# Attention and a mixture of experts in one kernel: query groups of 256, maxima ahead of low parts

**Profile.** How to read it: one execution, slowest core, us unless ns; L and a number is a source line. 1 busy time by engine, 2 the same in 40 slices (tenths; PEclk the granted TensorE clock), 3 DMA queues, 4 the chain that set the end, 5 groups by cost and what they waited for, 6 DMA issues and landing times.

```text
span 264.5 us, 4573 instructions
## 1 busy us (share of the span) xinstructions
PE 233.3 (88%) x1590; PEld 211.6 (80%) x1590; DVE 147.9 (56%) x340; ACT 119.0 (45%) x275; POOL 142.2 (54%) x163
## 2 busy tenths in 40 slices
PE   8898695978898888979999999999999489888994
PEld 8797594766686666779999999999988278788993
DVE  5945756277517867353545454545576535785462
ACT  1644240240264444733454545454477426546461
POOL 4029005888888810014666665656068888888300
PEclk9999898999999999999999999999999959999999
DMA  6799700111111021001222222222111113112011
GB/s 198 310 309 332 196 2 30 41 40 42 40 40 41 30 72 30 0 10 32 74 68 74 68 72 72 71 71 61 36 36 42 46 45 71 40 42 69 22 40 41
DMA packets 23047, 19.53 MB, mean 74 GB/s; under 512 B 3280, under 2 KB 19696, under 8 KB 22768
## 3 DMA queue, kind: packets, MB, share of 16 engines
q1 hardware_dynamic: 20000, 14.71, 18.5%
q0 software_dynamic: 2048, 4.20, 5.8%
q10 hardware_dynamic: 976, 0.33, 0.5%
HBM read 10.97 MB, written 8.26 MB: 73 GB/s over the span
## 4 chain that ended last, share of the span: by engine, by line
PE 67%; DVE 12%; POOL 6%; ACT 5%; issue 5%; DMA 3%; ACTq 1%; POOLq 0%; DVEq 0%
PE ps L1037 13%; PE ps L1023 13%; DVE part_max L598 7%; PE ps L848 5%; POOL wtab L380 5%; PE ps L789 4%; PE ps L791 4%; PE ps L790 4%; PE ps L910 3%; PE ps L797 3%; PE ps L923 3%; PE ps L919 3%; PE ps L920 3%; DMA w_raw<-in_L_attn_w_proj_dram 2%; ACT pf L455 2%
## 5 line engine op out<-in xcount | busy, mean ns | idle before, releaser
L343 POOL COPY wst<-wtab 128x1156 f32 x39 | 45.0, 1153 | 51.3 <-DVE y_sb L735 51.2
L608 DVE TENSOR_TENSOR pl<-pf,ph 128x512 fp32r<-128x512 f32 x48 | 35.2, 733 | 34.4 <-ACT pf L455 33.4
L455 ACT ACTIVATE pf<-ps 128x512 f32<-128x512 f32 x64 | 38.0, 594 | 28.9 <-PE ps L791 21.7
L454 ACT ACTIVATE ph<-ps 128x512 fp32r<-128x512 f32 x48 | 28.7, 599 | 38.6 <-PE ps L791 35.7
L598 DVE TENSOR_REDUCE part_max<-ps 128x1 f32<-128x1024 f32 x32 | 38.8, 1219 | 10.9 <-PE ps L848 8.6
L353 POOL DMA_INDIRECT slots_in<-hl,slots x32 | 32.8, 1024 | 21.8 <-DVE slots L674 14.8
L1037 PE MATMUL ps<-wst,mid 128*128 128x128 f32 x312 | 41.3, 275 | 0.9 <-DVE x_sb L625 0.9
L380 POOL DMA_INDIRECT wtab<-slots_out,slots x32 | 33.0, 1031 | 16.1 <-DMA slots_out<-y_sb 8.4
L1023 PE MATMUL ps<-xgT,wst 128*128 128x128 f32 x312 | 41.3, 275 | 0.0
L727 DVE TENSOR_SCALAR mid<-ps,wst 128x128 f32<-128x128 f32 x78 | 23.7, 346 | 28.9 <-PE ps L1023 28.9
L1037 PEld LDWEIGHTS ps<-wst,mid 128*128 128x128 f32 x312 | 38.0, 192 | 1.1 <-issue 1.0
(11 more groups left out here) (145 smaller groups left out, 359.0 us busy)
## 6 DMA issues: line engine op xcount, KB each, us to landing
wtab<-in_L_ffn_W_dram SPq DMA_DIRECT2D x16, 256.0 KB, 6.2
xg<-slots_in SPq DMA_DIRECT2D x39, 64.0 KB, 2.0
slots_out<-y_sb SPq DMA_DIRECT2D x39, 64.0 KB, 1.5
slots_in<-wst SPq DMA_DIRECT2D x2, 1024.0 KB, 5.0
x_sb<-in_L_attn_x_dram SPq DMA_DIRECT2D x4, 256.0 KB, 4.9
out_dram<-x_sb SPq DMA_DIRECT2D x3, 256.0 KB
wtab<-in_L_ffn_b_dram SPq DMA_DIRECT2D x1, 512.0 KB, 7.4
slots_in<-hl,slots POOLq DMA_INDIRECT x32
```

The costliest lines, as they stand in the source:

```text
L343: pool.tensor_copy(wst[:, t % 4, :], wtab[:, bass.ds(experts[t], 1), :].rearrange("p a n -> p (a n)")).then_inc(Z["staged"], 1)
L455: act.activation(pf[:, i % 3, :], ps[:, st_bank(i), :], ACT.Exp).then_inc(Z["pf_done"], 1)
L608: dve.tensor_tensor(pl[:, i % 3, :], pf[:, i % 3, :], raw(ph[:, i % 3, :]), ALU.subtract).then_inc(Z["lo_done"], 1)
```

**Old kernel.**

| | before |
|---|---|
| median of 3 runs | 266.45 us (265.16 to 271.34) |
| profiled execution, its own time | 266.31 us |
| its span in the profile | 264.5 us |
| TensorE busy (matmuls) | 233.3 us, 88% |
| VectorE busy | 147.9 us, 56% |
| ScalarE busy | 119.0 us, 45% |
| GpSimd busy | 142.2 us, 54% |
| chain that ended last: TensorE, VectorE, GpSimd | 67%, 12%, 6% |

**Task.**

```python
xn = _layernorm(x)                        # x is 1 x 2048 x 128, float32
q, k, v = split(einsum('bse,he->bsh', xn, w_qkv), 3)
scores = einsum('bqh,bkh->bqk', q, k) * scale
out = einsum('bqk,bkh->bqh', softmax(scores), v)
att = einsum('bsh,eh->bse', out, w_proj) + b_proj
h = xn @ W_in + b_in                      # 8 experts, two per token
route = top-2 of softmax(h @ W_gate + b_gate), renormalised
mid = relu(einsum('nd,edh->neh', h, W1) + b1)     # 128 -> 512
eout = einsum('neh,ehd->ned', mid, W2) + b2       # 512 -> 128
ffn = einsum('ne,ned->nd', route, eout) @ W_out + b_out
return x + att + ffn
```

**Modification.** The groups become eight of 256 queries, four of them ahead of the experts (the same 1,024 queries as before), and those four are whole. So 16 steps of 512 columns and split probabilities ahead of the experts become 16 of twice 256 and whole; behind the experts 16 split steps of 512 become 16 of twice 256. Each group makes four pairs for the next. In the steps VectorE takes the maxima ahead of the low part. A second pair of one step stands behind that step's values. `prefix` is issued at step 1, not 3. The blocks of the experts' result are transposed one or two steps later, and the waits for their PSUM banks are counted from the step.

```diff
-    GROUPS = [(0, 256), (256, 256), (512, 512), (1024, 512), (1536, 256), (1792, 256)]
-    PRE = 3
-    WHOLE = 2
-
-    PAIR_STEP = [[4, 5, 5, 6], [1, 2, 2, 3, 3, 4, 4, 5], [1, 2, 4, 5, 7, 8, 10, 11], [1, 4, 7, 10], [1, 2, 3, 4], []]
+    GROUPS = [(256 * g, 256) for g in range(8)]
+    PRE = 4
+    WHOLE = 4
+
+    PAIR_STEP = [[4, 5, 5, 6]] + 6 * [[1, 2, 4, 5]] + [[]]
...
-    BLOCK_AT = {12: 0, 21: 1, 25: 2}
+    BLOCK_AT = {14: 0, 22: 1, 26: 2}
...
                 for k in range(STEPS[g]):
-                    if FIRST[g] + k >= PLAIN:
-                        low(FIRST[g] + k)
                     for m in pairs_at(g, k):
                         pair_max(g + 1, m)
                     if k == PAIR_STEP[g][-1]:
                         row_max(g + 1)
+                    if FIRST[g] + k >= PLAIN:
+                        low(FIRST[g] + k)
...
-                    low(i)
                     for m in pairs_at(g, k):
                         pair_max(g + 1, m)
                     if g + 1 < NG and k == PAIR_STEP[g][-1]:
                         row_max(g + 1)
+                    low(i)
...
-                for m in pairs_at(g, k):
-                    if m == 0:
-                        pe.wait_ge(Z["q_hi_ready"], g + 2)
-                    if g > PRE:
-                        pe.wait_ge(Z["moe_added"], 1)
-                    pair(g + 1, m)
+                for m in pairs_at(g, k)[:1]:
+                    step_pair(g, k, m)
+
+            def step_pair(g, k, m):
+
+                if m == 0:
+                    pe.wait_ge(Z["q_hi_ready"], g + 2)
+                blocks = sum(at < FIRST[g] + k - BASE_B for at in BLOCK_AT)
+                if g >= PRE and blocks > 0:
+                    pe.wait_ge(Z["moe_added"], blocks)
+                pair(g + 1, m)
...
-                    if g == 0 and k == 3:
+                    if g == 0 and k == 1:
                         prefix()
                     beside(g, k)
                     if i >= 2:
                         values(i - 2)
+                    for m in pairs_at(g, k)[1:]:
+                        step_pair(g, k, m)
...
-            def moe_transpose(b):
+            def moe_transpose(b, pairs):
                 pe.wait_ge(Z["c_ready"], TB * (b + 1))
-                if b == 0:
-                    pe.wait_ge(Z["max_read"], FIRST_PAIR[PRE + 2])
-                else:
-                    pe.wait_ge(Z["max_read"], FIRST_PAIR[NG])
+                pe.wait_ge(Z["max_read"], pairs)
...
                     if s in BLOCK_AT:
-                        moe_transpose(BLOCK_AT[s])
+                        moe_transpose(BLOCK_AT[s], FIRST_PAIR[g + 1] + sum(at <= k for at in PAIR_STEP[g]))
```

More of the change, by code:

```diff
@@ L1101, in _ @@
             values(LAST - 1)
-            moe_transpose(NR - 1)
+            moe_transpose(NR - 1, FIRST_PAIR[NG])
             for r in range(ROUNDS[NG - 1]):
```

**Forecast.** The prediction took TensorE, less its stalls, to bound the kernel. About -7 us ahead of the experts and -1.5 behind them led to 258 us, 253 to 264.5 in 8 of 10 cases.

**After the run.** New time over old: 0.9285, so faster.

The kernel after takes 246.69 us (median of 4 runs, 246.29 to 248.52) against 268.89 us for the kernel before in the runs beside it (265.16 to 271.36): ratio 0.9285, 95% interval 0.9218 to 0.9353.

What follows compares the result with a forecast made beforehand.

Steps and rivals of the forecast that it cites:

- "-10", the stalls ahead of the experts: Ahead of the experts: spreading pairs and taking maxima first leaves perhaps 2 of 11.8 us TensorE idle time, -10 us.
- four pairs moved away (-1.8): Four pairs of maxima matmuls move behind the experts at 0.46 us each: -1.8 us ahead, +1.8 us behind.
- +3.4 for the steps: Ahead of the experts: sixteen steps, as whole steps of 256 in place of split steps of 512, cost +3.4 us.
- +1 for two more group edges: Ahead of the experts: two more group edges cost about +1 us, an estimate; the same was charged behind them.
- -7: Ahead of the experts: the sum of stalls, moved pairs, steps and group edges, about -7 us.
- the standstill of 4.9 us and the half clock behind it (2.8): Behind the experts: later transposes of the first block's combined rows should mostly remove both losses, -7 us.
- +4 for added work: Behind the experts: moved pairs +1.8, sixteen steps +1.1 and two more group edges about +1 us.
- counted 1.5: Behind the experts: -7 against +4 gives -3 us, counted as -1.5 since the gather still paces VectorE's combining.
- The other side's argument: VectorE's gather wait holds the maxima, stall and half clock only move: about 271 us; chance of slower 0.07.

**Why the prediction was right in kind and too small in size.**

The prediction named 258 us, 253 to 264.5; the kernel took 246.7, below the range.

**The main cause.** TensorE used to stand still while VectorE read a pair of maxima, since the next pair needs the same two banks, and now it hardly does. Its recorded idle time ahead of pairs fell from 13.9 us to 2.2 over the whole span. Two things made it stand still. Pairs were too close: from one to the next 2.0 us pass (0.46 of matmuls, a read of 1.22 and the handovers), and crowding the pairs of three groups of the new kernel again, with no work added, cost 10.1 us. And the read stood behind a subtraction that waited for ScalarE: putting only the maxima first, in the old kernel, gained 7.7 us. That much is shown by kernels that differ in nothing else.

**How the gain divides.** Maxima first and blocks later, together in the old kernel: about 10 us (7.7 and 5.1 alone, with 2 to 3 in common). The early prefix, the second pair behind the values and the waits counted from the step: 2 to 2.6 more (256.4 to 253.8; by the spans 2.1). The groups of 256 with their spread pairs, whole probabilities included: 7.1 (253.8 to 246.7, from two sets of runs; by the spans 7.2).

**The step that failed: "-10", the stalls ahead of the experts.** The prediction took 11.8 us of waiting in front of pairs there and left 2 of it. With four pairs moved away (-1.8), +3.4 for the steps and +1 for two more group edges, its sum for this part was -7, and it came to -12.4. By the distances between the groups' ends, the first group lost 2.9 us. The second lost 7.5, of which 1.8 are the four pairs that moved and 5.7 the stall. The next 512 queries went from 34.4 to 31.9: with the maxima first alone their group took 29.2, so this is 5.1 of stall less a price of 2.7. In the new kernel with the old groups it took 31.0, which makes 3.4 and 0.9 of the same two. So the stalls, with the low clock behind them, came to 12 to 13.7 us and not 10, and the price to 0.9 to 2.7 and not 4.4. Two terms were mis-sized, and one was left out.

- The stall was taken from the idle time in front of the matmul records, 11.8 us. That field understates a stall. With pairs crowded a late pair showed 1.32 us of idle time and lengthened its group by 1.6, since a matmul's record runs 0.39 us while the next one may start 0.23 after it, and the pair after a stall takes 0.57 to the next matmul, not 0.46. In the second group the field showed 4.0 us, and 5.7 were lost. The weight loads of the same pairs had waited 15.8 us for the same reads in the same stretch, from 34 to 111 us of the kernel before:

```profile
L848 PEld LDWEIGHTS ps<-xnT_hi,q_hi 128*128 128x128 f32 x40 | 6.4, 193 | 16.1 <-DVE part_max L598 15.8
```

In the kernel after they waited 1.7 us ahead of the experts. That field fell by 14.1 us, where the matmuls' own fell by 10.7 (11.8 to 1.1) and 12 to 13.7 were won. The Trainium skill, "Perfetto Trace Analysis", section "Tensor Engine Instruction (MATMUL, LD_WEIGHTS)", says that the end of a matmul's record is estimated from its size, not observed. The records here agree: each runs 0.39 us with the next start 0.23 us after its own, so a stall is read from starts.
- The steps were charged +3.4. Of that, 2.2 were whole against split (16 times 0.14, which is 1.58 less 1.44). Putting split probabilities back into two groups made those two 0.8 us longer, not shorter (32.7 us against 31.9), so this part was no price: the split steps did not reach 1.44 ahead of the experts. The rest, two groups of 256 for one of 512, is small too. With the maxima first, the group of 512 took 29.2 to 31.0 us in three kernels, and two groups of 256 take 31.9, with the projections and the output rows of one more group in them.
- The clock was left out. From 30.4 to 50 us the granted clock was 0.83 before and 0.91 after. In the kernel before, a stretch of the first group ran at the lower of the two levels behind pairs that had waited (TensorE's timeline):

```profile
42.04 0.73 PE L848 MATMUL ps<-xnT_hi,q_hi 128*128 128x512 f32 x2 [1.47 <-DVE part_max L598]
44.09 1.17 PE L848 MATMUL ps<-xnT_hi,q_hi 128*128 128x512 f32 x2 [1.32 <-DVE part_max L598]
45.06 1.91 PE L910 MATMUL ps<-pf,xn 128*128 128x256 f32 x4
```

Four records that take 1.03 us elsewhere took 1.91. In the kernel after, two pairs of the first group still waited, but less, and the clock stayed at 1.00 behind them:

```profile
42.95 0.73 PE L848 MATMUL ps<-xnT_hi,q_hi 128*128 128x512 f32 x2 [0.45 <-DVE part_max L598]
...
45.00 0.73 PE L848 MATMUL ps<-xnT_hi,q_hi 128*128 128x512 f32 x2 [0.62 <-DVE part_max L598]
```

A mean of 0.83 against 0.91 over 19.6 us is 1.6 us of matmul time at full clock, an estimate, more than half of the first group's gain of 2.9. The shorter waits are the rest. No run has the early prefix or the second pair's new place alone, but the traces tell them apart in part. In the kernel before, the read of the group's first pair, issued at 38.38 us, began only at 40.77, behind VectorE's arithmetic for the expert slots, which had waited for the `prefix` matmuls (VectorE's timeline):

```profile
37.00 0.29 DVE L658 COPY tot<-ps 128x128 f32<-128x128 f32 x1 [2.66 <-PE ps L962]
...
40.68 0.18 DVE L674 CAST slots<-slot_f 128x32 int32<-128x32 f32 x1
40.77 1.22 DVE L598 TENSOR_REDUCE part_max<-ps 128x1 f32<-128x1024 f32 x1
```

With `prefix` two steps earlier that arithmetic was done at 39.15, the first pair, issued at 38.95, was read from 39.62, and the second did not wait. So the wait of 1.47 us before is that of `prefix`, and the one of 1.32 that of two pairs in one step.

**The experts' stage was not in the sum.** It lost 2.4 us, 79.0 to 76.6. It opens with the output rows of the last attention group: 512 queries in two rounds before, 256 in one after. From its first matmul to the fourth tile's it took 9.4 us (111.26 to 120.70) before and 7.0 (98.87 to 105.87) after; with the old groups in the new kernel the stage took 79.0 again. TensorE idled 0.7 us in the stage and not 2.1, and eight of its matmuls for output rows now stand ahead of the experts.

**Behind the experts: right, and discounted too far.** The forecast that the standstill of 4.9 us and the half clock behind it (2.8) would mostly go held: with only the blocks moved in the old kernel TensorE stood 1.6 us in that stretch, the clock stayed at 1.00 and the stage lost 5.0 us. The price of +4 for added work was too high: with the old groups the stage took 68.1 us in the otherwise new kernel, with the new ones 69.8, so the groups cost 1.7. A gain of 6.1 and a price of 1.7 make the measured 4.5, where the prediction counted 1.5. Of the 11.3 us between forecast and result, 5.4 lie ahead of the experts, 2.4 in their stage and 3.0 behind them.

**The other side's argument**, that VectorE's wait for the gather would hold the maxima and only move the stall, showed a trace of itself (the 1.6 us on low parts, with the blocks alone moved) and no more: in the kernel after, the pairs behind the experts waited 1.1 us in all.

**What to carry to other kernels.**

Where two engines hand one buffer to and fro, the round trip is a rate of its own: count the trips per stretch of work and spread them before making the engines faster. In a program-ordered engine put what another engine waits for ahead of what only waits. Size a TensorE stall by the distance between starts, not by the idle field in front of a matmul; the weight loads' idle time came closer here. And add to a long standstill the stretch at half clock that follows it.

**What the runs showed of the hardware.**

The granted clock fell to 0.50 for 5.6 us behind a standstill of 4.9 us with almost no matmul in it; with waits of 1.3 and 0.3 us and matmuls in between it stayed at 1.00. In the first group of the kernel before it fell also behind two shorter waits: 0.53 from 44.0 to 47.4 us, behind waits of 1.47 and 1.32 us with only one pair between them. With the pairs crowded in the new kernel there were waits of 1.32 us too, but with 2.8 us of matmuls between two of them, and the clock was 1.00 in each of the three groups. The Trainium skill, "TensorE: Matmul & The Clock Gate", section "What's actually happening", calls the lower of the two levels, 1.2 and 2.4 GHz, the default, which activity releases. The standstill agrees: the clock was at 1.00 again from 218.5 us on, with TensorE at work since 212.4.

Twice 256 fp32r columns cost little more than 512 at once: a split step took 1.44 us against 1.37, with twice the matmuls and weight loads. A float32 matmul of 256 columns took 0.43 us (two records each, four records in 0.86) against 0.12 for an fp32r one, so three fp32r matmuls are slightly cheaper on TensorE than one whole, and here that difference never reached the end of the kernel.
